# Ids repeated over 128 partitions, and several copies and loads of a tower kernel put in another order

**Profiler page.** One profiled execution on the slowest core, in us unless ns is written; L12 is line 12 of the kernel. 1 busy time (PEld: TensorE's weight loads), 2 busy tenths in 40 slices (PEclk: granted clock), 3 DMA queues, 4 the chain that ended last, 5 costly groups with the idle time before them and its releaser, 6 DMA issues.

```text
span 838.6 us, 19157 instructions
## 1 busy us (share of the span) xinstructions
PE 779.1 (93%) x6156; PEld 663.8 (79%) x6156; DVE 685.0 (82%) x1143; ACT 607.0 (72%) x1124; POOL 507.6 (61%) x500
## 2 busy tenths in 40 slices
PE   4276879999999999999999999999999999999998
PEld 3175658888888888888979797978888888888876
DVE  6397899898989898988888888888888888888343
ACT  2136678787777878787878787878787878776464
POOL 6777877767776767676767676767676760000000
PEclk9678899999999999999999999999999999999999
DMA  4563112121211111112111111212121211014210
GB/s 110 154 173 88 26 22 35 22 37 22 30 27 29 27 28 27 29 27 30 28 30 28 29 28 24 34 22 35 20 37 20 36 20 25 15 25 129 93 46 1
DMA packets 109757, 34.90 MB, mean 42 GB/s; under 512 B 86193, under 2 KB 106009, under 8 KB 109589
## 3 DMA queue, kind: packets, MB, share of 16 engines
q1 hardware_dynamic: 93852, 30.38, 15.5%
q0 software_dynamic: 15872, 4.09, 6.2%
HBM read 19.42 MB, written 4.76 MB: 29 GB/s over the span
## 4 chain that ended last, share of the span: by engine, by line
PE 68%; DVE 15%; issue 7%; ACT 4%; SPq 3%; DMA 3%; DVEq 1%; ACTq 0%
PE p_x L501 8%; PE p_x L502 8%; PE p_x L503 8%; PE p_z L550 6%; PE p_sum L486 5%; PE p_sum L488 5%; PE p_g L540 4%; PE p_g L541 3%; PE p_g L542 3%; PE p_z L554 3%; DVE sq_lo L1032 3%; DVE g L1041 3%; DVE sq_hi L1022 3%; PE p_xt L525 2%; DVE hot L956 2%
## 5 line engine op out<-in xcount | busy, mean ns | idle before, releaser
L460 POOL DMA_INDIRECT emb<-in_tbl,ids x496 | 507.4, 1023 | 181.9 <-issue 147.2
L749 ACT ACTIVATE sq<-p_sum 128x512 f32<-128x512 f32 (+1 forms) x448 | 272.1, 615 | 32.0 <-PE p_sum L488 30.2
L1032 DVE TENSOR_TENSOR sq_lo<-sq,sq_hi 128x512 fp32r<-128x512 f32 x384 | 263.5, 697 | 37.4 <-ACT sq L749 28.3
L501 PE MATMUL p_x<-sq_hi,v_hi 128*128 128x512 f32 x384 | 181.9, 474 | 4.4 <-DVE sq_lo L1032 4.4
L1022 DVE CAST sq_hi<-sq 128x512 fp32r<-128x512 f32 (+1 forms) x256 | 120.5, 471 | 40.4 <-ACT sq L749 38.1
L748 ACT ACTIVATE sq_hi<-p_sum 128x512 fp32r<-128x512 f32 x192 | 119.1, 620 | 46.9 <-PE p_sum L488 46.8
L503 PE MATMUL p_x<-sq_lo,v_hi 128*128 128x512 f32 x384 | 151.7, 395 | 0.0
L502 PE MATMUL p_x<-sq_hi,v_lo 128*128 128x512 f32 x384 | 151.5, 395 | 0.0
L783 ACT CAST g<-p_g 128x640 fp32r<-128x640 f32 x128 | 90.9, 710 | 55.3 <-PE p_g L542 55.3
L486 PE MATMUL p_sum<-emb_t,sel 117*128 117x256 bf16 x448 | 127.1, 284 | 1.7 <-DVE emb_t L1051 0.9
L554 PE MATMUL p_z<-g,w 128*128 128x128 f32 x624 | 126.4, 261 | 0.0
(11 more groups left out here) (134 smaller groups left out, 1090.0 us busy)
## 6 DMA issues: line engine op xcount, KB each, us to landing
bd<-en SPq DMA_DIRECT2D x512, 19.5 KB
emb<-in_tbl,ids POOLq DMA_INDIRECT x496
ids_h<-ids_dram SPq DMA_DIRECT2D x7, 500.0 KB
r_w<-in_w1t SPq DMA_DIRECT2D x1, 2496.0 KB, 17.5
z_dram<-g SPq DMA_DIRECT2D x32, 64.0 KB, 1.8
small_dram<-found SPq DMA_DIRECT2D x1, 1536.0 KB, 6.5
rows<-small_dram SPq DMA_DIRECT2D x15, 96.0 KB
z_dram<-z_sb SPq DMA_DIRECT2D x16, 64.0 KB, 1.6
```

Source lines behind the costliest of these rows:

```text
L460: nc.gpsimd.indirect_dma_start(out=emb[s][:, f, :], out_offset=None, in_=tables[f], in_offset=bass.IndirectOffsetOnAxis(ap=ids_sb[s][:, f: ...
L501: nc.tensor.matmul(p_x1[:, :], v_hi[:, k, :], sq_hi[slot][:, :], start=(k == 0), stop=False)
L749: nc.scalar.activation(sq[slot][0:rows, :], p_sum[step % 2][0:rows, :], ACT.Square).then_inc(sq_done, 1)
L1032: nc.vector.tensor_tensor(sq_lo[slot][:, :], sq[slot][:, :], sq_hi[slot][:, :], ALU.subtract).then_inc(lo_done, 1)
```

**Old kernel.**

| | before |
|---|---|
| time, median of 3 (lowest to highest) | 839.43 us (838.39 to 839.76) |
| time of the profiled execution | 840.38 us |
| its span | 838.6 us |
| TensorE busy | 779.1 us, 93% |
| VectorE busy | 685.0 us, 82% |
| ScalarE busy | 607.0 us, 72% |
| GpSimd busy | 507.6 us, 61% |

**Task.**

```python
e = jnp.stack([tbl_0[ids[:, 0]], ..., tbl_38[ids[:, 38]]], axis=1)      # (2048, 39, 16)
x = e
for W in (W0, W1):                                                       # (128, 39*39), (128, 128*39)
    inter = (x[:, :, None, :] * e[:, None, :, :]).reshape(B, last * F, D)
    x = jnp.einsum('bid,hi->bhd', inter, W)
    outs.append(x.sum(axis=-1))
z = jnp.concatenate(outs, axis=-1)
h = jnp.concatenate([z, dense_ctx], axis=1)
h = jnp.maximum(h @ W_top1 + b_top1, 0.0)
h = jnp.maximum(h @ W_top2 + b_top2, 0.0)
y = h @ W_top3
```

**Modification.** The ids of the small tables are repeated over 128 instead of 125 partitions (125 are still read). ScalarE copies the found rows of the first three tables ahead of the constants. The split of tile 0 is taken apart: the gathered rows are split before the last table's rows come out, the looked-up rows behind it, under a semaphore of its own. The high half of w1 is copied in three pieces in tile 0 instead of in one in the start. The natural-order copies stand one place earlier, at the end of step 0 of a chunk, and the low one has a wait of its own for the g products. The ids of the gathers are loaded in the tile before, and z1 is stored one chunk later.

```diff
-            ids_h = [sb(f"ids_h{n}", [ROWS, BATCH], f16, room) for n in range(3)]
+            ids_h = [sb(f"ids_h{n}", [128, BATCH], f16, room) for n in range(3)]
...
-                sp.dma_start(ids_h[f % ID_BUFFERS][:, :], ids_dram[f:f + 1, :].broadcast_to([ROWS, BATCH])).then_inc(ids_spread[f % ID_BUFFERS], 16)
+                sp.dma_start(ids_h[f % ID_BUFFERS][:, :], ids_dram[f:f + 1, :].broadcast_to([128, BATCH])).then_inc(ids_spread[f % ID_BUFFERS], 16)
...
             load_small((None, 1), 1)
+            load_ids((None, 2), 0, GATHERED)
...
-                    if c == 0 and more:
-                        load_ids((t[0], t[1] + 2), s, pair_cnt(t, GATHERED, GATHERED))
+                    if c == CHUNKS - 1 and more_ids:
+                        u = (t[0], t[1] + 1)
+                        load_ids((t[0], t[1] + 3), 1 - s, pair_cnt(u, GATHERED, GATHERED))
...
-                    if c == 1 and not first:
+                    if c == 2 and not first:
                         save_z1(before(t), 1 - s)
...
                 pe.wait_ge(parts_b, cnt(t, 2, 2))
+                pe.wait_ge(small_set, cnt(t, 1, 1))
...
-                    if k == 1:
-                        act.wait_ge(en_mm, cnt(t, CHUNKS, c + 1))
-                        if not (first and c < 2):
-                            act.wait_ge(bd_in[c % 2], cnt(t, 2 * 128, 128 * (c // 2)))
-                        nc.scalar.copy(en[c % 2][:, 0, :, :], en_bank()).then_inc(en_h, 1)
...
                         square((t[0], t[1] + 1), step + AHEAD - STEPS)
+                    if k == 0:
+                        act.wait_ge(en_mm, cnt(t, CHUNKS, c + 1))
+                        if not (first and c < 2):
+                            act.wait_ge(bd_in[c % 2], cnt(t, 2 * 128, 128 * (c // 2)))
+                        nc.scalar.copy(en[c % 2][:, 0, :, :], en_bank()).then_inc(en_h, 1)
...
+                    if first and k == 3 and c < 3:
+                        w1_first(c)
...
+            for f in range(3):
+                found_parts(f)
             act.wait_ge(consts_in, 16 * 9)
             nc.scalar.copy(sel[:, :, :], r_sel[:, :, :]).then_inc(prep_a, 1)
-            found_parts(0)
             nc.scalar.copy(bd[0][:, :, :, :, :], r_diag[:, :, None, :, :].broadcast_to([128, 2, NT, EIGHT, GJ])).then_inc(prep_a, 1)
-            found_parts(1)
+            found_parts(3)
             nc.scalar.copy(bd[1][:, :, :, :, :], r_diag[:, :, None, :, :].broadcast_to([128, 2, NT, EIGHT, GJ])).then_inc(prep_a, 1)
-            found_parts(2)
+            found_parts(4)
...
-            for f in range(3, NS - 2):
+            for f in range(5, NS - 2):
                 found_parts(f)
-            act.wait_ge(w1_in, 16)
-            nc.scalar.copy(w1[:, :, 0:HID], r_w1[:, :, :]).then_inc(w1_high, 1)
+            rows_split((None, 0), 0, 0)
             found_parts(NS - 2)
+            rows_split((None, 0), 0, 2)
...
-            split((None, 0), 0, 0, found[:, 0, :, :, :])
-            split((None, 0), 0, 2, None)
+            small_parts((None, 0), 0, found[:, 0, :, :, :])
...
             for f in range(1, NS):
+                if f == NS - 1:
+                    split_rest((None, 0), 0, 1)
                 one_hot(f, range(PER))
+                if f == NS - 1:
+                    split_rest((None, 0), 0, 3)
...
                 dve.wait_ge(en_h, cnt(t, CHUNKS, c + 1))
+                ge(dve, g_mm, cnt(t, 2 * CHUNKS, 2 * (c - 1)))
...
-                    if k == 1:
-                        natural_low(t, c)
...
-                    if first and k == 4 and c < 3:
+                    if first and k == KT - 1 and c < 3:
                         w1_rest(c)
...
                         low((t[0], t[1] + 1), step + AHEAD - STEPS)
+                    if k == 0:
+                        natural_low(t, c)
```

More of the change, by code:

```diff
@@ L153, in cin_tower_kernel @@
             r_tot = sb("r_tot", [FIELDS, HID], fp32, room)
-            ids_h += [sb(f"ids_h{n}", [ROWS, BATCH], f16, room) for n in range(3, ID_BUFFERS)]
+            ids_h += [sb(f"ids_h{n}", [128, BATCH], f16, room) for n in range(3, ID_BUFFERS)]
         with ExitStack() as room:
@@ L192, in cin_tower_kernel @@
         raw_in, tab_in, consts_in, w1_in = sem("raw_in"), sem("tab_in"), sem("consts_in"), sem("w1_in")
-        half_swap, v_fixed, v_high = (sem(n) for n in ("half_swap", "v_fixed", "v_high"))
+        half_swap, v_fixed, v_high, small_set = (sem(n) for n in ("half_swap", "v_fixed", "v_high", "small_set"))
         top_in, y_out = sem("top_in"), sem("y_out")
@@ L374, in load_block, with tile @@
                     sp.dma_start(dst, src).then_inc(block_in[s], 16)
-            def tile(t, s, more, first=False, last=False):
+            def tile(t, s, more, more_ids=True, first=False, last=False):
                 for c in range(CHUNKS):
@@ L413, in _ @@
                 tile((i, 2), 0, more=True)
-            tile((None, TILES - 3), 1, more=True)
-            tile((None, TILES - 2), 0, more=False)
-            tile((None, TILES - 1), 1, more=False, last=True)
+            tile((None, TILES - 3), 1, more=True, more_ids=False)
+            tile((None, TILES - 2), 0, more=False, more_ids=False)
+            tile((None, TILES - 1), 1, more=False, more_ids=False, last=True)
             sp.wait_ge(z2_mm, TILES - 1)
@@ L749, in square, with rows_split @@
                 nc.scalar.activation(sq[slot][0:rows, :], p_sum[step % 2][0:rows, :], ACT.Square).then_inc(sq_done, 1)
-            def split(t, s, n, small):
+            def rows_split(t, s, n):
                 if n == 0:
@@ L756, in split @@
                     nc.scalar.copy(parts[:, :, 0, 0:NL], emb_by_dim(s)).then_inc(parts_a, 1)
-                    ge(act, rows_in[s], pair_cnt(t, 16, 16 * s))
-                    nc.scalar.copy(parts[:, :, :, NL:FIELDS], small.rearrange("p f a d -> p d a f"))
                 if n == 2:
@@ L762, in split, with small_parts, w1_first @@
                     nc.scalar.copy(parts[:, :, 1, 0:NL], resid[:, :, 0:NL]).then_inc(parts_a, 1)
+            def small_parts(t, s, small):
+                ge(act, rows_in[s], pair_cnt(t, 16, 16 * s))
+                nc.scalar.copy(parts[:, :, :, NL:FIELDS], small.rearrange("p f a d -> p d a f")).then_inc(small_set, 1)
+            def w1_first(n):
+                js = slice(n * FIELDS // 3, (n + 1) * FIELDS // 3)
+                act.wait_ge(w1_in, 16)
+                nc.scalar.copy(w1[:, js, 0:HID], r_w1[:, js, :]).then_inc(w1_high, 1)
             def transposed_a(t, s):
@@ L813, in tile @@
                         square((t[0], t[1] + 1), step + AHEAD - STEPS)
+                    if k == 0:
[3 more added lines that the diff above has]
+                        nc.scalar.copy(en[c % 2][:, 0, :, :], en_bank()).then_inc(en_h, 1)
                     for n in (0, 2):
                         if step == PARTS_AT[n] and not last:
-                            split((t[0], t[1] + 1), 1 - s, n, rows[1 - s][:, :, :, :])
+                            rows_split((t[0], t[1] + 1), 1 - s, n)
+                            if n == 0:
+                                small_parts((t[0], t[1] + 1), 1 - s, rows[1 - s][:, :, :, :])
+                    if first and k == 3 and c < 3:
+                        w1_first(c)
                     if step == STEPS - AHEAD and last:
@@ L835, in _ @@
                 act.wait_ge(spread_mm, n + 1)
-                nc.scalar.copy(ids_h[0][:, n * 512:(n + 1) * 512], p_sum[n % 2][0:ROWS, :]).then_inc(spread_out, 1)
+                nc.scalar.copy(ids_h[0][0:ROWS, n * 512:(n + 1) * 512], p_sum[n % 2][0:ROWS, :]).then_inc(spread_out, 1)
             act.wait_ge(tab_in, 16 * NS)
@@ L955, in one_hot @@
                     ge(dve, hot_used, n - RING + 1)
-                    nc.vector.tensor_scalar(hot[n % RING][:, :], ids_h[f % ID_BUFFERS][:, :], r_iota[:, c:c + 1], None,
+                    nc.vector.tensor_scalar(hot[n % RING][:, :], ids_h[f % ID_BUFFERS][0:ROWS, :], r_iota[:, c:c + 1], None,
                                             ALU.is_equal).then_inc(hot_made, 1)
@@ L983, in w1_rest, with split_rest @@
                 js = slice(n * FIELDS // 3, (n + 1) * FIELDS // 3)
-                dve.wait_ge(w1_high, 1)
+                dve.wait_ge(w1_high, n + 1)
                 nc.vector.tensor_tensor(w1[:, js, HID:2 * HID], r_w1[:, js, :], w1[:, js, 0:HID], ALU.subtract).then_inc(w1_low, 1)
+            def split_rest(t, s, n):
+                dve.wait_ge(parts_a, cnt(t, 2, n // 2 + 1))
+                if n == 1:
+                    nc.vector.tensor_tensor(resid[:, :, 0:NL], emb_by_dim(s), parts[:, :, 0, 0:NL], ALU.subtract).then_inc(parts_b, 1)
+                if n == 3:
+                    nc.vector.tensor_tensor(parts[:, :, 2, 0:NL], resid[:, :, 0:NL], parts[:, :, 1, 0:NL], ALU.subtract).then_inc(parts_b, 1)
             dve.wait_ge(raw_in, 16 * 3)
@@ L1117, in tile @@
                         z2_of((t[0], t[1] - 1), 1 - s)
-            split_rest((None, 0), 0, 1)
```

(1 more changed line is left out.)

**Outcome.** The edit saved 2.5% of the run time.

| | before | after |
|---|---|---|
| time, median of 4 runs each (lowest to highest) | 839.6 us (838.39 to 840.53) | 818.12 us (817.42 to 818.75) |
| time of the profiled execution, its span | 840.38 us, 838.6 us | 817.71 us, 815.9 us |
| TensorE busy | 779.1 us, 93% | 782.6 us, 96% |
| VectorE busy | 685.0 us, 82% | 686.2 us, 84% |
| ScalarE busy | 607.0 us, 72% | 606.3 us, 74% |

The ratio of after to before is 0.9745 (95% interval 0.9728 to 0.9762): 21.5 us faster, and 818.1 us stands beside the 819 us forecast.

What follows compares the result with a forecast made beforehand. Two stretches could move: the start, held by VectorE's wait through TensorE and ScalarE, and the main loop's low-copy wait. 13 + 1.3 - 2 + 8 = 20.3 us, so 839.4 becomes about 819 us, between 812 and 827.

Steps and rivals of the forecast that it cites:

- the sooner gather ids: Loading the gathers' ids sooner was counted as worth nothing, since nothing was thought to wait for gathers.
- The wait of 13.9 us in the start: Start: copying three tables' rows ahead of the constants removes VectorE's 13.9 us hold, perhaps 1 us returning: 13 us gained.
- The wider repeat of the ids: Start: repeating the ids wider may land them sooner; nothing was counted for it.
- The split of tile 0 ahead of the last table: Behind the last table: 2.3 us off the serial chain, 1.02 us back into the one-hot stream; 1.3 us net gain.
- nothing here waits for gathers: Premise for counting the sooner loading of gather ids as worth nothing: no wait in the kernel is for gathers.
- The pieces of w1: Tile 0: w1's copy moves there from the start in three ScalarE pieces, VectorE's pieces wait for them; 2 us lost.
- The main loop: TensorE waits 10.6 us for the low natural-order copy; placing it about one copy earlier gives back 8 us.
- The way to a slower kernel: Low copy waits for g products, 0.5 us in 64 chunks: 32 us against 12 us gained, 859 us; slower 0.04.

**Why the prediction was right in its time and wrong in its terms.**

The forecast of 819 us (812 to 827) held, with 818.1 us measured, and the direction was right. Of its four terms, the one of the start had nearly the right size under the wrong cause, the one of the loop was right in its mechanism and a little small, and what the two others and the sooner gather ids did came to nothing in sum.

The main causes of the measured outcome are two parts of the change. The ids repeated over 128 instead of 125 partitions are worth 11.0 us (828.05 us with that alone, 839.07 us before), and the natural-order copies one place earlier 10.6 us (828.68 us with them put back, 818.12 us with them). On the kernel before, the two without the rest of the change gave 818.31 us.

1. **The wait of 13.9 us in the start, counted as 13 us.** VectorE's one-hot stream waited that long for TensorE, which waited for ScalarE, whose copy of the constants stood 24.8 us waiting for its transfer; the prediction took the wait away by copying three tables' rows ahead of the constants. The size was nearly right: the one-hot stream no longer waits for TensorE. The cause was wrong. The step that failed is "The wider repeat of the ids may land them sooner; I count nothing for it", together with giving the wait to the order of ScalarE's copies. ScalarE waited 24.8 us because the constants' transfers stood behind four narrow repeats: issuing them took 18.7 us before and 4.9 us after. With the width alone ScalarE's wait fell to 13.8 us and VectorE's to 3.0 us. With the order alone the kernel took 836.07 us, 3.0 us faster: VectorE then waited 5.3 us for the next ids, and ScalarE 9.7 us for w1. I had followed the wait to the transfer and stopped there; the next question was why it landed at 37.8 us.

2. **The split of tile 0 ahead of the last table, counted as 1.3 us net.** The local gain is there, 2.5 us between the last one-hot and the transposes less 1.0 us in the one-hot stream. It did not show in the end; the split was not run by itself. The premise that failed, though stated for the gather ids, is "nothing here waits for gathers": in the kernel after, ScalarE waits 2.27 us in tile 0 for the gathers of tile 1, which the shorter start doesn't bring forward. With the two main parts alone the first transposes came 4.4 us later than in the kernel after, and tile 0 was 2.7 us shorter.

3. **The pieces of w1, copied in tile 0 and not in the start, counted as 2 us lost.** This was not run by itself. They are 1.57 us each on ScalarE, and tile 0 is longer than without the lesser parts, but the late gathers stand in the same tile; how much is whose stays open.

4. **The main loop, counted as 8 us of TensorE's 10.6 us of waiting for the low half of the natural-order copy.** The mechanism was right and the size a little small. With these copies put back the kernel was 10.6 us slower; on the kernel before with the wide repeats they raised the gain from 11.0 to 21.6 us. In the traces 8.4 us of the first and 10.1 us of the second lie between the first transposes of the first tile and those of the last. The loop of the kernel after shows only 0.3 us a tile less than before, because GpSimd's gathers fall otherwise. In the kernel before GpSimd pauses 1.8 to 3.0 us in each of twelve tiles, waiting for its ids, in a stretch where VectorE is late for TensorE; a tile with that pause takes 43.1 to 43.3 us, one without it 43.5 us (the first tiles of the kernel with the wide repeats alone), and the kernel after has no such pause. The shorter start takes it away from the earlier tiles, the sooner gather ids from the later ones. Counted as nothing, the sooner ids alone made the kernel before slower: 842.82 against 839.89 us.

5. **The way to a slower kernel, 0.5 us a chunk from the low copy's new wait for the g products.** It did not come. The lateness of VectorE in the second chunk looked like it, but putting the copy back in three of four chunks left the kernel at 818.99 us: the wait only passed from the z2 products (6.1 to 3.0 us) to the g products (8.0 to 11.5 us).

So the sum was near partly by luck: the width's 11.0 us came in the place of the order's 13, 10.6 in the place of 8, and the small gains of the start were lost again in tile 0 and in tiles without GpSimd's pause.

**What to carry to other kernels.**

When a wait ends with a transfer, look at the queue ahead of it before moving its reader: the time of each issue and the DMA share of the stretch show whether an earlier transfer holds it. A transfer over 125 partitions can cost more than one over 128 with three rows unused. A gain in the start ends where the next supplier, here the gathers, is late; read when each supplier of the first tiles finishes before adding up such gains. A pause of an engine that is off the critical path can be worth keeping where it falls, here 0.3 to 0.4 us in a tile.

**What the runs showed of the hardware.**

The repeats over 125 partitions held the transfers to 126 GB/s at 0.41 of the DMA engines (27 to 37 us of the kernel before); over 128 partitions, with constants behind them, it was 319 GB/s at all of them (12 to 22 us with the width alone; 158 GB/s at 0.68 in the kernel before in the same stretch). With the width alone the issue of the nine constants went from 18.7 to 4.8 us.

VectorE's casts go slower beside GpSimd's gathers. In two pairs of tiles of the kernel before (170 to 343 us), the three 128x512 casts that ran in a pause of GpSimd took 0.41 to 0.42 us; the other 45 took 0.48 us in the mean, a third of them over 0.5 us. Behind the last gather, which ended at 689.7 us, no cast took more than 0.43 us. All casts of that line, 170 to 343 us and then 692 to 800 us (shortest, median and longest in ns):

```profile
L1022 DVE CAST sq_hi<-sq x64: 414/427/633, 174.1 to 342.3; 128x512 fp32r<-128x512 f32 x48, 96x512 fp32r<-96x512 f32 x16
```

```profile
L1022 DVE CAST sq_hi<-sq x30: 410/418/430, 692.3 to 766.7; 128x512 fp32r<-128x512 f32 x22, 96x512 fp32r<-96x512 f32 x8
```

That slow casts come only while GpSimd gathers is shown; what the two engines share is not.

The Trainium skill, page "SBUF — State Buffer", section "Who interferes with whom", says that VectorE's two-port modes, which casts can enter, contend with GpSimd for a port pair, and that the second to come blocks fully. The trace agrees that casts are slower beside gathers; that they run in such a mode no run here shows. The longest cast of that stretch took 0.63 us, 0.22 us over the shortest, so none was held for the 0.94 us of a gather.
